# Products that nobody reads on TensorE in the first slots of a token mixer

**Profiler page.** How to read it: one execution, slowest core, us unless ns; L and a number is a source line. 1 busy time by engine, 2 the same in 40 slices (tenths; PEclk the granted TensorE clock), 3 DMA queues, 4 the chain that set the end, 5 groups by cost and what they waited for, 6 DMA issues and landing times.

```text
span 4954.4 us, 170251 instructions
## 1 busy us (share of the span) xinstructions
PE 4493.3 (91%) x64799; PEld 3661.4 (74%) x64799; DVE 3606.6 (73%) x10875; ACT 3658.7 (74%) x7819; POOL 2290.2 (46%) x2603
## 2 busy tenths in 40 slices
PE   8999995699999999999999999999999999999964
PEld 7888885477777777777777777777777777777742
DVE  3444443247888888888888888888888888888865
ACT  3444442377888888888888888888888888888843
POOL 2334432144554545555455555555555555455532
PEclk9999997599999999999999999999999999999975
DMA  6877876366666666666667666666666666666541
GB/s 199 253 235 231 257 227 177 81 173 184 185 182 177 185 176 186 181 185 181 178 179 190 181 185 186 182 186 177 181 179 183 184 182 185 177 180 190 162 102 31
DMA packets 787259, 895.69 MB, mean 181 GB/s; under 512 B 241827, under 2 KB 694880, under 8 KB 774368
## 3 DMA queue, kind: packets, MB, share of 16 engines
q1 hardware_dynamic: 786200, 884.70, 64.1%
q10 hardware_dynamic: 264, 0.10, 0.0%
HBM read 500.05 MB, written 384.61 MB: 179 GB/s over the span
## 4 chain that ended last, share of the span: by engine, by line
PE 57%; DVE 12%; ACT 8%; issue 5%; DMA 0%; DVEq 0%; POOL 0%; POOLq 0%; ACTq 0%
PE ps L1102 13%; PE ps L1089 10%; ACT y L886 7%; PE ps L1121 7%; PE ps L1197 5%; PE ps L1130 4%; PE ps L1146 4%; PE ps L1186 4%; PE ps L1160 4%; PE ps L1173 3%; PE ps L1076 2%; DVE y L969 1%; DVE bn L1022 1%; DVE xn L1007 1%; DVE var L946 1%
## 5 line engine op out<-in xcount | busy, mean ns | idle before, releaser
L763 POOL TENSOR_SCALAR gv<-gv 128x400 f32<-128x400 f32 (+1 forms) x512 | 488.6, 954 | 1673.1 <-DVE xn L1007 1445.3
L1102 PE MATMUL ps<-hid,fa 121*128 121x384 f32 (+1 forms) x2048 | 808.6, 477 | 42.9 <-DVE t L1031 30.6
L351 PE MATMUL cps<-toep,xin 114*128 114x190 f32 (+2 forms) x3456 | 773.1, 338 | 38.7 <-issue 19.8
L886 ACT ACTIVATE y<-ps 128x1089 f16<-128x1089 f32 (+1 forms) x512 | 572.9, 1119 | 314.5 <-PE ps L1186 314.5
L1089 PE MATMUL ps<-w1t,xnt 97*121 97x192 f32 x3200 | 708.9, 332 | 4.8 <-issue 4.2
L297 ACT ACTIVATE xo<-cps 128x180 f32<-128x180 f32 (+3 forms) x576 | 367.6, 638 | 442.4 <-PE cps L354 442.4
L328 DVE SCALAR_TENSOR_TENSOR xo<-cps,xo 128x180 f32<-128x180 f32 (+3 forms) x576 | 362.8, 630 | 450.8 <-ACT xo L297 450.1
L351 PEld LDWEIGHTS cps<-toep,xin 114*128 114x128 f32 x3456 | 529.2, 193 | 102.0 <-issue 25.0
L975 DVE CAST hq<-y 128x1092 fp8e5<-128x1092 f16 (+1 forms) x512 | 537.0, 1049 | 53.1 <-DVE y L969 0.5
L840 ACT ACTIVATE hid<-ps 121x384 f32<-121x384 f32 (+1 forms) x1024 | 438.0, 428 | 174.2 <-PE ps L1089 174.0
L969 DVE TENSOR_SCALAR y<-y,b1q 128x364 f16<-128x364 f16 (+1 forms) x1536 | 476.0, 365 | 107.9 <-ACT y L886 107.9
(11 more groups left out here) (110 smaller groups left out, 9654.6 us busy)
## 6 DMA issues: line engine op xcount, KB each, us to landing
a_d<-arow SPq DMA_DIRECT2D x448, 288.0 KB, 5.2
acol<-a_d SPq DMA_DIRECT2D x384, 300.0 KB
xin<-in_items SPq DMA_DIRECT2D x96, 1008.0 KB
g_d<-mixed SPq DMA_DIRECT2D x512, 150.0 KB
tok<-x_d SPq DMA_DIRECT2D x64, 1134.4 KB
out<-o_sb SPq DMA_DIRECT2D x448, 136.1 KB
x_d<-xo SPq DMA_DIRECT2D x48, 990.0 KB, 11.9
grow<-g_d SPq DMA_DIRECT2D x128, 312.0 KB, 10.5
```

The lines of the kernel that those rows point to most:

```text
L351: last = nc.tensor.matmul(ps[2 * (m % DEEP)][:, (r0 - o0) * GC:(r1 - o0) * GC], xb, toep[e % 2][0:GP, c, at * GC:(at + r1 - r0) * GC], sta ...
L763: nc.gpsimd.tensor_scalar(v, v, 0.0, None, ALU.max).then_inc(v_cut, 1)
L886: nc.scalar.activation(y16[n % 2][:, :, 0:w], ps[:, MIXP:MIXP + FM, 0:w], ACT.Copy).then_inc(y16_ready, 1)
L1102: nc.tensor.matmul(ps[0:M, ROW, 0:(s1 - s0) * H], fa[:, :], hid[part][:, 0:s1 - s0, :].rearrange("p j h -> p (j h)"), start=True, stop=Tru ...
```

**Old kernel.**

- median of 3 runs: 4963.41 us (4961.54 to 4970.19)
- the profiled execution: 4956.23 us, its span 4954.4 us
- PE busy: 4493.3 us, 91% of the span
- DVE, ACT, POOL busy: 73%, 74%, 46%
- granted clock, mean: 0.958

**Task.**

```python
# layer 0
lat = depthwise_conv(x, kernel)
x = lat * x + bias + x
t = x.reshape(64, 3025, 96)
# layer 1, mixer: _ln_t and _attn_ref
h = relu(bn(_ln_t(t) @ w1.T))              # 96 -> 192
X = fft(h, axis=1, norm='ortho')
xr = relu(X.real * rd - X.imag * idg + rb)
xi = relu(X.imag * rd + X.real * idg + ib)
t = t + bn(ifft(xr + 1j * xi, axis=1, norm='ortho').real @ w2.T)
# layer 1, feed-forward, 8-bit floats in, 16-bit sums
t = t + qlinear(relu(qlinear(_ln_t(t), W1, b1)), W2, b2)
```

**Modification.** One helper, `keep_busy`, issues products of the 128x128 identity with itself, in 32-bit floats, into the first 128 columns of PSUM bank DOWNP. Nobody reads them there: `down`, the bank's owner, starts at slot 42. Forty are issued before the loop over the slots, and in each of slots 0 to 9 (GATE is 10) two stand ahead of `rows(g - 1, 1)` and three behind `widen(g, 0)`, ahead of `rows(g, 0)`.

```diff
+            def keep_busy(times):
+                for _ in range(times):
+                    nc.tensor.matmul(ps[:, DOWNP, 0:128], ident[:, :], ident[:, :], start=True, stop=True)
+
+            keep_busy(40)
             for g in SLOTS_G:
+                filling = 0 <= g < GATE
                 if here(g - GATE):
                     columns(g - GATE)
                 if here(g - INV):
                     inverse(g - INV)
+                if filling:
+                    keep_busy(2)
                 if here(g - 1):
                     rows(g - 1, 1)
                 if here(g):
                     widen(g, 0)
+                if filling:
+                    keep_busy(3)
                 if here(g - MIX):
                     mix(g - MIX)
                 if here(g):
                     rows(g, 0)
```

**Estimate beforehand.** TensorE at half clock was taken to bound the first ten slots: two low and eight high give -11 us, ten high -18, slots 10 to 14 another 3 to 6 or nothing; expected -17, 4946 us, range 4932 to 4965.

**After the run.** Change in run time: -0.42%.

In 15 runs of each kernel side by side the changed kernel took 4943.35 us (median, 4925.93 to 4958.10) against 4961.54 us (4950.10 to 4975.78). The ratio is 0.9958, 95% interval 0.9946 to 0.9971: 0.29 to 0.54% faster. The profiled execution has a span of 4946.7 us.

The account below looks back on a forecast made before the run.

Parts of the forecast that it names:

- Slots 0 to 9 are bound by TensorE at half clock, and the gain there reaches the end: Mixer's first ten slots: 6.18 us each, TensorE busy four fifths or more at 1.2 GHz; gains should arrive at the end.
- The forty fit into the idle time ahead of the first turn and raise the clock, but it may fall again before it: Before the first turn: forty products take 11 to 20 us of 23.85 us idle, perhaps ending some 5 us early.
- An added product costs 0.50 us at the low clock and 0.27 at the high one: Each added 128-column product, estimated from two 192-column products taking 1.49 us at low clock and 0.82 us at high.
- Two slots at the low clock, each 1.5 us longer, then eight at 4.4 us: Slots 0 to 9: two slots lose 3 us, eight at high clock gain 14 us, about -11 us.
- Slots 10 to 14 give another 3 to 6 us, or nothing: Slots 10 to 14, partly at half clock before: a gain of 3 to 6 us, or nothing, since they wait for VectorE.
- all ten high: Slots 0 to 9: if all ten ran at the high clock, the change would give -18 us.

**Why the prediction was right, and which of its terms were off.**

The forecast was a gain of about 17 us, by a higher clock in the mixer's first ten slots. Measured were 18.2 us between the medians (the interval is 14 to 27 us). In the two traces, the stretch from the first token turn to the `columns` of slot 15 became 17.0 us shorter. The main cause is what was forecast: TensorE's clock in slots 0 to 9 went from 1.2 to 2.4 GHz, a slot from 6.18 to 3.90 us, and the stretch from the first token turn to the first `columns` from 65.52 to 46.63 us. That it is the clock, and not the products as such, is shown by a kernel with 72 products ahead of the loop and none in the slots: clock 1.0 at the first turn, the same stretch 44.28 us.

- *Slots 0 to 9 are bound by TensorE at half clock, and the gain there reaches the end.* Right in the main: 5.18 of a slot's 6.18 us were TensorE's own work. With the products in the slots alone, without the forty ahead of the loop, the kernel took 4941.33 us beside 4958.82 us, ratio 0.9968 (0.9951 to 0.9985). The rest of the span beyond slot 15 varies by more than the gain in single profiled executions (3942.3 to 3975.1 us), so it is the medians and the stretches that show the gain, not two spans.
- *The forty fit into the idle time ahead of the first turn and raise the clock, but it may fall again before it.* Right, and it did fall: they ended 7.00 us ahead of the turn, and the granted clock was 0.50 again from 895 us on. Alone they gave nothing that the runs can show, 4961.68 us against 4958.82, ratio 1.0001 (0.9983 to 1.0018), and the stretch to the first `columns` stayed as it was (65.53 us against 65.52).
- *An added product costs 0.50 us at the low clock and 0.27 at the high one.* Both somewhat too high. Where 72 products stood in a row, 90 records (45 products) at the high clock took 10.05 us from start to start, 0.22 us a product; in another kernel 19 records of the forty, at the low clock, took 4.05 us, 0.43 us a product. The forty took 10.88 us in all, just under the 11 to 16 forecast for a clock that rises on the way. The forecast scaled the time of a row that ends with its last product, and a product overlaps the start of the next: at the low clock such a row is 1.49 us long, but work that follows it at once starts 1.28 us after it.
- *Two slots at the low clock, each 1.5 us longer, then eight at 4.4 us.* This is the mis-sized term. The clock was back about 6 us after the first turn, so only a part of slot 0 was slow, and that slot took 6.64 us where it had taken 7.77. A slot at the high clock took 3.90 us and not 4.4, because the products cost nothing there: with five in each slot, with two (one ahead of each wait), and in slots with none, the slot is 3.90 us. Of this, TensorE's own work is 2.79 us, as forecast (2.8), and it waits 0.53 and 0.58 us for ScalarE's hidden tile if nothing fills the time. The forecast added the products' 1.3 us and unfilled waits of 0.3 us, where the products only stand in the waits.
- *Slots 10 to 14 give another 3 to 6 us, or nothing.* They gave back 1.89 us, after a new wait that had already cost 3.21 us; the forecast had neither. The step overlooked that faster slots reach the first `columns` before their data: the intermediate of the first image is stored and loaded again, and TensorE now waits 3.21 us for that load. Behind this wait the clock is at 0.50 through slots 10 to 13 and into slot 14 (0.50 in every window of 5 us from 950 to 975 us). Before the change slots 12 and 13 had a part at 1.0 (mean clock 0.83 from 975 to 980 us). With that wait filled by 14 more products, slot 10 ran at 1.0 and slots 10 to 14 took 33.29 us in place of 37.57, in one execution; but the clock fell all the same behind a wait of 1.85 us for VectorE in slot 11. So the fall starts behind the wait for the load, and filling it does not cure the slots that follow.

That the sum came out within 1.2 us is in part luck, since its errors cancel. The faster slots gave 22.1 us (18.89, and the 3.21 of the new wait, which lies in the same stretch). The forecast had 11 for two slots low and eight high, and 18 for all ten high. The new wait took 3.21 us of this back and the slots behind it another 1.89, where a gain or nothing was forecast.

The Trainium skill, TensorE: Matmul & The Clock Gate, section "HAM oscillation — how this bites in real kernels", says that a wait for the next piece from DMA throttles TensorE again, so that the next burst of work starts cold. The trace agrees in the main: TensorE waited 3.21 us for the loaded columns, and the granted clock fell to 0.50 half a microsecond into the work behind the wait. The first `columns` took 1.58 us there, and 1.15 us where 14 products filled the wait.

What stays open: why the span beyond slot 15 differs by up to 33 us between profiled executions, and whether the gain from filling the wait at slot 10 reaches the end of the kernel, since that kernel was executed once.

**What to carry to other kernels.**

A stretch in which TensorE is mostly busy and still at 1.2 GHz is worth a look at its short waits: here two waits of about half a microsecond in each slot kept the clock down for 65 us, and filling them in the first two slots was enough for the whole stretch. Put such products where the engine waits anyway, next to the work that is to profit: those that ended 7.5 us ahead of it brought nothing here. Then ask what the faster stretch will now wait for, since that wait can take the clock down again.

**What was not expected of the hardware.**

The same slots ran at either clock. Without products in the slots TensorE was busy 4.00 of 5 us and granted 0.50 (forty products ahead of the loop and none in the slots, 925 to 930 us); with products in slots 0 and 1 alone it was busy 3.31 of 5 us in the same window of time and granted 1.00. Work that had not raised the clock in 65 us held it at its high level for over 30 us. Pauses of 0.53 and 0.58 us did not take it down; it was down after pauses of 1.85 us (slot 11, with the wait ahead of it filled), 3.21 and 7.00 us.

Doubling the clock took the slot from 6.18 to 3.90 us, not to half. TensorE's own part did fall by nearly half, from 5.18 to 2.79 us, but the two waits for ScalarE stayed: 0.58 and 0.42 us at the low clock, 0.58 and 0.53 us at the high one.
